# Turning the negative row maxima to rows in two pieces of 64 rows, and new orders of jobs

**Trace summary.** The page is one execution under the profiler, slowest core; times in us unless marked ns, Lnnn a source line. Parts: engine busy times, 40 slices in busy tenths (PEclk is TensorE's granted clock), DMA queues, the critical chain, the costliest instruction groups (busy, mean ns, idle before and its releaser), DMA issues.

```text
span 281.3 us, 6590 instructions; the slowest of 8 cores (276.4 to 281.3 us)
## 1 busy us (share of the span) xinstructions
PE 270.3 (96%) x2158; PEld 118.4 (42%) x2158; DVE 248.5 (88%) x814; ACT 197.9 (70%) x418; POOL 159.8 (57%) x250
## 2 busy tenths in 40 slices
PE   8999999999999898999999999999999999999976
PEld 3635443435443142334433334344244323554564
DVE  6759999989999898998999999999999999556791
ACT  2214238684678967978889998998989789789311
POOL 5109338643575268638327574862066597898951
PEclk9899999999999999999999999999999999999999
DMA  7925665740315974275470522317214263013004
GB/s 149 289 89 142 156 175 171 179 129 23 96 39 143 253 160 113 75 149 155 125 188 10 141 82 59 79 41 183 49 40 143 36 180 69 21 23 94 2 0 150
DMA packets 30162, 30.95 MB, mean 110 GB/s; under 512 B 7598, under 2 KB 25006, under 8 KB 30128
## 3 DMA queue, kind: packets, MB, share of 16 engines
q1 hardware_dynamic: 29168, 29.79, 41.8%
q10 hardware_dynamic: 960, 0.74, 0.9%
HBM read 18.08 MB, written 10.60 MB: 102 GB/s over the span
## 4 chain that ended last, share of the span: by engine, by line
PE 72%; DVE 9%; DMA 6%; SPq 4%; ACT 3%; issue 3%; POOL 2%; ACTq 0%; POOLq 0%; DVEq 0%
PE ps_out L733 19%; PE ps_max L687 14%; PE ps_exp L705 10%; PE ps_exp L780 5%; PE ps_max L790 5%; DVE scratch L1198 3%; PE ps_exp L938 3%; ACT probs L1033 3%; DMA q_stack<-qk_parts 3%; PE ps_exp L819 2%; DMA hT_c<-in_wmod 2%; PE ps_exp L744 2%; PE ps_out L952 2%; PE ps_max L832 1%; DMA o_rden<-reciprocals 1%
## 5 line engine op out<-in xcount | busy, mean ns | idle before, releaser
L1033 ACT ACTIVATE probs<-ps_exp 128x512 f32<-128x512 f32 (+2 forms) x320 | 154.0, 566 | 21.5 <-PE ps_exp L705 19.6
L1198 DVE CUSTOM_DVE_ANT_0 scratch<-ps_max,causal 128x128 bf16<-128x128 f32 (+3 forms) x256 | 110.3, 483 | 2.9 <-PE ps_max L687 2.1
L687 PE MATMUL ps_max<-k_stack,q_stack 62*128 62x512 f16 (+3 forms) x384 | 85.2, 328 | 2.7 <-DMA q_stack<-qk_parts 0.9
L1202 DVE TENSOR_REDUCE mx_low<-ps_max 128x1 f32<-128x512 f32 x128 | 80.6, 680 | 2.9 <-PE ps_max L687 2.7
L733 PE MATMUL ps_out<-probs,v_ones 128*32 128x512 f32 (+3 forms) x768 | 76.9, 483 | 0.6 <-POOL probs L1447 0.5
L705 PE MATMUL ps_exp<-q_stack,k_stack 64*128 64x512 f16 (+3 forms) x384 | 75.8, 327 | 1.1 <-issue 1.1
L1447 POOL TENSOR_SCALAR_AFFINE_SELECT probs<-probs 128x512 f32<-128x512 f32 x64 | 40.1, 635 | 40.1 <-ACT probs L1033 38.6
L687 PEld LDWEIGHTS ps_max<-k_stack,q_stack 62*128 62x128 f16 x384 | 25.9, 93 | 58.3 <-DVE mx L1198 24.2
L705 PEld LDWEIGHTS ps_exp<-q_stack,k_stack 64*128 64x128 f16 x384 | 24.6, 94 | 32.3 <-ACT probs L1033 17.9
L733 PEld LDWEIGHTS ps_out<-probs,v_ones 128*32 128x32 f32 x768 | 17.1, 108 | 21.6 <-issue 10.8
L1198 DVE DVE_READ_ACCUMULATOR2_ANT mx<- 128x1 f32 x256 | 20.8, 81 | 0.0
(11 more groups left out here) (131 smaller groups left out, 318.7 us busy)
## 6 DMA issues: line engine op xcount, KB each, us to landing
qk_parts<-stage SPq DMA_DIRECT2D x36, 128.0 KB, 2.6
outputs<-o_raw SPq DMA_DIRECT2D x14, 256.0 KB, 3.6
xa<-in_x SPq DMA_DIRECT2D x6, 512.0 KB, 5.5
q_stack<-qk_parts SPq DMA_DIRECT2D x12, 192.0 KB, 4.1
k_stack<-qk_parts SPq DMA_DIRECT2D x12, 192.0 KB, 4.5
w<-in_w SPq DMA_DIRECT2D x2, 1024.0 KB, 7.7
o_num<-outputs SPq DMA_DIRECT2D x14, 128.0 KB, 3.5
o_rden<-reciprocals SPq DMA_DIRECT2D x14, 128.0 KB, 3.7
```

Source lines behind the costliest of these rows:

```text
L687: last = nc.tensor.matmul(dve_bank("M", i)[:, at:at + width], q_stack[rows, p % Q_RING, e, P * t:P * t + P], k_stack[rows, 4 * b + g, e, H ...
L1033: nc.scalar.activation(probs[:, n % RING, at:4:2, 0:width] if heads > 1 else probs[:, n % RING, at, 0:width], act_bank("E", i)[:, 0:heads ...
L1198: ins = nc.vector.tensor_tensor_reduce(scratch[:, DVE_BANK[DVE_SLOT["M", i]], at:at + width], bank[:, at:at + width], causal[:, HALF - wid ...
L1202: ins = nc.vector.tensor_reduce(mx_low[:, p % 2, x, evens[0], t:t + 1], bank[:, 0:width], AX_X, ALU.max)
```

**Old kernel.**

| | before |
|---|---|
| time, median of 3 runs (lowest to highest) | 284.49 us (281.38 to 307.78) |
| time of the profiled execution | 283.06 us |
| its span, slowest core | 281.3 us (cores 276.4 to 281.3) |
| TensorE busy (PE) | 270.3 us, 96% |
| VectorE busy (DVE) | 248.5 us, 88% |
| ScalarE busy (ACT) | 197.9 us, 70% |
| GpSimd busy (POOL) | 159.8 us, 57% |
| mean granted TensorE clock | 0.994 to 1.000 |
| TensorE's share of the chain that ended last | 72% |

**Computes.**

```python
h = layernorm(x) * (1 + ca) + sa
Q, K, V = split_heads(h @ WQ.T), split_heads(h @ WK.T), split_heads(h @ WV.T)
scores = where(causal, Q @ K.T / sqrt(16), NEG)
m = max(scores, axis=-1, keepdims=True)
e = exp(scores - m)
attn = e / sum(e, axis=-1, keepdims=True)
x = x + ga * (join_heads(attn @ V) @ WO.T)
h = layernorm(x) * (1 + cb) + sb
x = x + gb * ((h @ W1.T + b1) @ W2.T + b2)
```

**Modification.** The tile that holds the split maxima is 128 columns wide in place of 32; columns 32 to 127 are zeros, written once by VectorE. The single matmul of 128 rows and 32 columns against a 128x128 identity becomes two of 64 rows and 128 columns, each against its own 64x64 block of the identity. The first writes columns 0 to 63 of the bank and the second columns 64 to 127; the second waits for the end of the first. In the order of TensorE's jobs an `r` now stands for one piece, and other jobs may stand between the two. The orders of all five engines are new (three are cut here).

```diff
--- before.py
+++ after.py
@@ -96,42 +96,43 @@
 EXP_END = [sum(len(exp_slots(i)) for i in range(n + 1)) for n in range(STEPS)]
 
 PE_ORDER = """
-GvMMMvMaMMvMMMMaMMvMMMMrmMMMMEEEMqMMqMMEEqqMMMVrEMEEMqMMqMEMMEEvMMEvMMEMEEVMEEMrVVEEMMMEvMEvMMqE
-MMqMMEVMEEEMMEMMEaMEEMVrMEVVEMMMPMMEMPMEMMVMMEEVEEEMMMPMEMMPMEMaMrEEMMVVMMEEMEVMEMEqqMEMEMEVMEME
-aEMEMVEEMMVqMMqEMEMVEMMEMEVEMEEEMMVMMEEaMEMVEMMEMEvvMMVrMEMEqMMqMEMEVEMEMVMEEMVEMEMqMMqEMMEvEMME
-vMMEMVMMEEMEEMqMMqEMEMVMMVMEEEMMvvMMMEEEVrEMMEMEqqMEMEVMMEEwwEEMMVEEEMEMVVEMEMwwEEMMqqEMEMEMVMEE
-MEMrVMEEMEMqqMMEMVMEEEMEVMEMEEMVEMEMVMEEMMEEVVMrEMbEMEMMErVMEMEEEMVMEEMMEEMVEEMMEEMVMMEEEMVMEMEc
-MEEMVrMEEMVEMMEVMEMEvMEMvMMEEVMEEMEEMVMEEMVEMEMrMEVMEEEMEMVMEEMEEMVEMMEVEMEMVMEEMEEcMMEMVEMEMEMr
-VEMMEVVEMEEMEffMMEVMMEEEEMMEEMVEMEMVVMMEEEMVEMEMMEVMEMEEMVEMMEEEMffrMEEEMEMVMEEEEMMVMEEMEEMVMEEM
-MEMEMEMVVMEEMEEMVMEEMwwEEMEMEVMMEEwwEMEMrVEMMEEEVMMEVEEMMEEMVEMVVMEMEEEMVEMEMEMEVEMEEMMVEMMEEEMV
-EMEMEccEVrwEEEEwwwEEEEVVVEEEfffEEEEVVEEEfEEzEEEzEEVEEEEVEEEVVVzVczcwwwwfffTfTffffKKKKK
+GvMMMvaMMMvMMMMaMMvMMMrMrmMMMEEMMqMMqMEEMqqEMEMMEVrMMrqMMqMEMEMEvMEvMEMEMEEMVEMEMVVEErMMvMEMErvM
+MqEMMqMMEVMEEEMMEMaMEMEEMVrMEVVMMrEMPMEMMPMMMEVMEMEVEEEMMMPEMMMPMEMaMrEMrEMVVMMEEEMVMEEMqqMEMEME
+VEMEMaEMEMVVMEMEqMMqMEEMVMEMEEMVMEEEEMMVMMEEaMEMVMEMMEvvMrMErEMVMEMEEqMMqMEMVMEEMEMVEMVEMMEqMMqM
+EMEvEMMEvMMVMEMEEMEMqMMqEMEMVMMVEMMEEMvvMMMEEEVrEMrMEMEqqMEMEVMMEEwwMEEMVEEEMEMVVEMEMwwEMEMqqEME
+MMEVMEEMEMrVrEMEMEMqqMEEMMEVMEMEVMEMEVMEEMEMVMEEMMEEVVMEMrrbEMEMEMrrVMEEMMEEVMEEEMEMMVEMMEEEMVME
+MEMEVMEMEcMEEMVrEMrEMVEMMEVMEMEvEMMvMMEEVMMEEEMEVEMEMVEMEMrMErVMEEEMEMVMEEMEEMVEMMEVEEMMVMEEcMME
+MEEMVMEEMEMrVEMrMEVVEMEEMEffMEMVMEEEMEMMEEMVMEEMVVMEEMEMVEMMEEMVMEEEMMVMEEEEMMffrMErEEMEMVMEEEEM
+MVMMEEEEMVMMEEMEMEEMVMVMEEMEEMVMEEMwwEEEMMEVEMMEwwrEMEMrVEMMEEEVEMMVEEMMEEMVEMVVEMMEEEMVMEEMEEMV
+MEEEMMVEMMEEEMVMEEMEccwrEErVEEEwwwEEEEVVVEEEfffEEEEVVEEEfEEzEEEzEEVEEEEVEEEVVVzVczcwwwwfffTfTfff
+fKKKKK
 """
 ACT_ORDER = """
...
 """
 DVE_ORDER = """
...
 """
 POOL_ORDER = """
...
 """
 SP_ORDER = """
-dxWdWndWnssqWlnUgxopWnisonsopuRlpqiRsoguiujRnpjsuiojqjpslsnssillonqupqouUsnnuiojnsuppnoipnqliuoj
-opnjiujpojiOijpnuiuoRojpujpnuiijOjO
+xWdddnWWnssqlnxgopWUWunisonsoplRpqRosijugRnpiosuijqjjpsulsnssllonqquipouUsnnuinojupnspoipunqlioj
+pnujjiopOojiijpnouijjuRoupnupiijOjO
 """
 
 
 
-PIECES = {"q": 2, "v": 2, "P": 2, "w": 2, "f": 2}
+PIECES = {"q": 2, "v": 2, "P": 2, "w": 2, "f": 2, "r": 2}
 FIRST_ITEM = {"a": 2, "q": 4, "m": 1}
 TO_ACT = "EraqvcPTG"
 TO_DVE = "Mwfmbz"
@@ -294,7 +295,7 @@
         rstd = sb("rstd", [P, 2, HT])
         mx = sb("mx", [P, 2, 2, 2, HT])
         mx_low = sb("mx_low", [P, 2, 2, 2, HT])
-        nmax = sb("nmax", [P, 2, 2, 16], F16)
+        nmax = sb("nmax", [P, 2, P], F16)
         nmax_rows = sb("nmax_rows", [32, 2, P], F16)
         neg_mean = sb("neg_mean", [P, HT])
         c_sb = sb("c_sb", [P, DH, B])
@@ -403,7 +404,7 @@
         qk_stored = [sem(f"qk_stored{i}") for i in range(4)]
         keys_loaded = [sem(f"keys_loaded{i}") for i in range(8)]
         queries_loaded = [sem(f"queries_loaded{i}") for i in range(8)]
-        mx_joined, nmax_step = (sem(n) for n in ("mx_joined", "nmax_step"))
+        mx_joined, nmax_step, nmax_cleared, first_rows = (sem(n) for n in ("mx_joined", "nmax_step", "nmax_cleared", "first_rows"))
         nmax_loaded = [sem(f"nmax_loaded{i}") for i in range(2)]
         masked, pv_done, o_copied = (sem(n) for n in ("masked", "pv_done", "o_copied"))
         num_moved = [[sem(f"num_moved{i}_{k}") for k in range(2)] for i in range(GROUPS)]
@@ -894,11 +895,16 @@
                 if t == 1:
                     last.then_inc(dve_filled, 1)
 
-            def maxima_to_rows(p):
-                pe.wait_ge(nmax_step, 3 * p + 3)
-                take_act_bank("r", p)
-                nc.tensor.matmul(act_bank("r", p)[0:32, 0:P], nmax[:, p % 2].rearrange("p k c -> p (k c)"),
-                                 ident_half[:, :], start=True, stop=True).then_inc(act_filled, 1)
+            def maxima_to_rows(p, x):
+                rows = slice(64 * x, 64 * x + 64)
+                if x == 0:
+                    pe.wait_ge(nmax_cleared, 1)
+                    pe.wait_ge(nmax_step, 3 * p + 3)
+                    take_act_bank("r", p)
+                else:
+                    pe.wait_ge(first_rows, p + 1)
+                nc.tensor.matmul(act_bank("r", p)[:, rows], nmax[rows, p % 2, :], ident_half[rows, rows], start=True, stop=True
+                                 ).then_inc(act_filled if x else first_rows, 1)
 
             def modulation(norm, fill):
 
@@ -984,7 +990,7 @@
                 elif job == "V":
                     values(item)
                 elif job == "r":
-                    maxima_to_rows(item)
+                    maxima_to_rows(item, piece)
                 elif job == "a":
                     transpose_a(item)
                 elif job == "q":
@@ -1358,6 +1364,7 @@
 
             nc.vector.memset(scratch[:, 0, :], 0.0).then_inc(warm_ready, 1)
             nc.vector.memset(unit_rows[:, :], MAX_UNIT).then_inc(rows_set, 1)
+            nc.vector.memset(nmax[:, :, :].bitcast(F32), 0.0).then_inc(nmax_cleared, 1)
 
             nc.vector.memset(q_stack[:, 0:4].rearrange("p g e s -> p (g e s)").bitcast(F32), 0.0).then_inc(queries_zeroed, 1)
             dve.wait_ge(cexp_done, 1)
@@ -1457,11 +1464,13 @@
                 whole = mx[:, p % 2].rearrange("p x e t -> p (x e t)")
                 nc.gpsimd.tensor_scalar(whole, whole, -1.0 / MAX_UNIT, 0.0, ALU.mult, ALU.add).then_inc(nmax_step, 1)
                 pool.wait_ge(nmax_step, 3 * p + 1)
+                if p == 0:
+                    pool.wait_ge(nmax_cleared, 1)
                 if p >= 2:
                     pool.wait_ge(act_filled, filled_for_act("r", p - 2))
-                nc.gpsimd.tensor_copy(nmax[:, p % 2, 0, :], whole).then_inc(nmax_step, 1)
+                nc.gpsimd.tensor_copy(nmax[:, p % 2, 0:16], whole).then_inc(nmax_step, 1)
                 pool.wait_ge(nmax_step, 3 * p + 2)
-                nc.gpsimd.tensor_tensor(nmax[:, p % 2, 1, :], whole, nmax[:, p % 2, 0, :], ALU.subtract
+                nc.gpsimd.tensor_tensor(nmax[:, p % 2, 16:32], whole, nmax[:, p % 2, 0:16], ALU.subtract
                                         ).then_inc(nmax_step, 1)
 
             def inverse_root(s, half, tiles=(0, HT), i=0):
```

More of the change, by code:

```diff
@@ L108 @@
+MEEEMMVEMMEEEMVMEEMEccwrEErVEEEwwwEEEEVVVEEEfffEEEEVVEEEfEEzEEEzEEVEEEEVEEEVVVzVczcwwwwfffTfTfff
+fKKKKK
 """
 ACT_ORDER = """
-dXXXHdXXXHdXXXXXhXXXXXhXXXXXXXXXXXXXXXXXhXoXXXXXXXXXXXoXXXXhHXXXXXXXXXXXXXHoXXXXXXXXXXXXXXXXXhoX
-XXXXXXXXHXXXXXXXXXXXXhHXXXXXXXXXhXXohXXXXXXXXXXhXXXXXXXXXXXXXXXXXXhXXXXXXXoXXXXXXXXXXXXXXhXXXXXX
-XhXXXXXXXXXoXXXXXXXXXXXXXXXXXXXXXXXXXXXXXXXoXXXXXXXXXXXXXXXoXXXXXXXXXXXXXXXoXXXXXXXXXXXXoXXXXXXX
+dXXXHdXXXHdXXXXXhXXXXXhXXXXXXXXXXXXXXXXXXhoXXXXXXXXXXXoXXHXXhXXXXXXXXXXXXXHoXXXXXXXXXXXXXXXXXhoX
@@ L113 @@
+XXXXXXXXHXXXXXXXXXXXXXhHXXXXXXXXhXXXohXXXXXXXXXhXXXXXXXXXXXXXXXXXhXXXXXXXXoXXXXXXXXXXXXXXhXXXXXX
+XXhXXXXXXXXXoXXXXXXXXXXXXXXXXXXXXXXXXXXXXXoXXXXXXXXXXXXXXXXoXXXXXXXXXXXXXXoXXXXXXXXXXXXXoXXXXXXX
 XXoXXXXXXXXXXXXXXXXXXXXXXXXXXXXXXXXoXXXXXXXXXXXXXXXXXXXXXXXXXoXXXXXXXXXXXXXXXXXXXXXXXXXXXXXXXXoX
@@ L116 @@
 DVE_ORDER = """
[L117 to L120, removed]
+BBlFRRRlRRRRRRxRRRxRRxRxRgRXRRRRRRRRRgRRRRRRRRRRRRRRRRRgRRRRRRRRRRRRRRRRRRxRiRRxxRRtRtRRRRRtRRRt
+xRRRnXRRRRRtRRRRRtRRRRRRRRtRRRRRiRRRRRRnRRRRitRRRRRRRRRRRRiRRRRRRRRRRRRRRRRRRRRRRRRRRRnRRRRRRRRR
+RRRRRRRRiynRRRyRRRRRRRRRyRRRRyRRRRRRRRRRRRRRRYRRRRRRRRRRiRRRRRRRRRRRRRRRRRRRRRRRRRRRRRRRRRRRRRin
+RRRRRRRRiRRRRRRRRRRRRRRRRRRRRRRnRiRiRRRRRRRRRRRRRRRRRRRRiRnRRRyRRyRRyiRRRRRyRRRRYRRRRRRRRRRRRRRn
 RiyyRyiyYRRRRRRRSRSCRCRRR
@@ L123 @@
 POOL_ORDER = """
-ZZZZZLZnLWknlIlkknkkNkknkkklkklLnZkILkNkklLZkngkgkkLlllgdnkdlkkklnknkkgklnJOnkkgknkAkkkkklkkkskk
-knskkkkknkkdkkdnkggkkkdJOdknskkksAJOggkgkkkdAsseeYY
+ZZZLnZZWZLknlIlknkkNkknkkZkkllkkLnkILkNkklZLkngkgkkLlllgdnkdkklklnlnkkkknggJOnkkknkkkkkAkklkkskk
+knkskkkknkdkkkdnkggkkkdJOdknskkksAJOggkgkkkdAsseeYY
 """
 SP_ORDER = """
-dxWdWndWnssqWlnUgxopWnisonsopuRlpqiRsoguiujRnpjsuiojqjpslsnssillonqupqouUsnnuiojnsuppnoipnqliuoj
-opnjiujpojiOijpnuiuoRojpujpnuiijOjO
+xWdddnWWnssqlnxgopWUWunisonsoplRpqRosijugRnpiosuijqjjpsulsnssllonqquipouUsnnuinojupnspoipunqlioj
+pnujjiopOojiijpnouijjuRoupnupiijOjO
 """
-PIECES = {"q": 2, "v": 2, "P": 2, "w": 2, "f": 2}
+PIECES = {"q": 2, "v": 2, "P": 2, "w": 2, "f": 2, "r": 2}
 FIRST_ITEM = {"a": 2, "q": 4, "m": 1}
```

**Forecast.** The prediction took TensorE to bound the kernel; -1.5 us (overlap) + 0.6 (second piece) - 0.5 (new orders) = -1.4 us from the profiled 283.06 us gave 281.7 us, with a range of 278.5 to 286.0.

**Outcome.** New time over old: 1.0133, so slower.

The changed kernel is slower by 1.3%: the ratio of its times to those of the kernel before is 1.0133, with a 95% interval of 1.0084 to 1.0183, about 3.7 us. Its six executions took 283.82 to 289.40 us (median 287.95), those of the kernel before had a median of 281.88 us. In three of the six some cores were held back by a lowered clock (their slowest cores at 0.982 to 0.988); the ratio leaves these executions out, and the other three took 283.82 to 287.10 us. The profiled execution took 285.45 us.

A forecast was written before the change was run, and what follows sets the result against it.

The forecast's parts named there:

- TensorE sets the time: Whole kernel: TensorE bounds it where the change acts, busy 270.3 of 281.3 us and hardly idle between first and last pass.
- a gain of 0.5 us from the new orders: Job orders of the engines: a further gain of 0.5 us, since TensorE's little idle time leaves them little.
- 0.6 us back for the wait of the second piece: Turns: 16 more matmuls and waits, up to 0.2 us each in two side-by-side passes, a little for near pairs; 0.6 us.
- a gain of 1.5 us from overlap: The 16 turns: a 64-column piece beside a score of the other half may cost next to nothing; gain 1.5 us.
- a price of the old turn of 0.04 to 0.15 us: Old turn, 225 ns: mostly hidden already, so it costs 0.04 to 0.15 us each, 0.6 to 2.4 us in all.
- The way to the slower side: Maxima to second scores: longer way loses some 0.4 us in 16 passes, 288.5 us; slower by over 2% had chance 0.07.

**Why the prediction was wrong.**

The prediction was 281.7 us, within 278.5 to 286.0, with no change as the likeliest case. Its sum was -1.5 us for overlap (a piece of 64 rows beside scores of the other half of the rows), +0.6 us for the wait of the second piece for the first, and -0.5 us for the new orders of jobs. Measured was 1.3% more than before, 3.7 us, and a median of 287.95 us.

**Cause.** The new orders and the two pieces both cost time, and each was measured alone: the new orders with the single matmul took 1.0087 of the time before, the two pieces with the old orders 1.0131. In the changed kernel the largest part is the start of the new orders. With the first 11 jobs of TensorE, 4 of VectorE and 11 of GpSimd put back, the ratio fell from 1.0133 to 1.0063, and without the pieces the same step took it from 1.0087 to 1.0018, 0.7% both times. The pieces add some 0.5% to the new orders (1.0133 against 1.0087). The intervals of these two overlap, but the median span of the cores at TensorE's full clock shows it too (280.9 against 279.9 us, and 277.8 us before).

**What was right.** TensorE sets the time, and its busy time hardly moved (270.3 to 269.8 us). A piece does overlap with scores of the other half: it starts 0.01 us after such a score, where the single matmul starts 0.31 us after it.

**The step with the largest error: a gain of 0.5 us from the new orders.** They cost 0.9% alone, 2.1 to 2.4 us. The prediction judged them by TensorE's idle time only, and the loss began on the other two engines: VectorE's normalisation, one job later than before, fell under GpSimd's clearing of `k_stack` and `q_stack` and took 3.52 us in place of 2.15, and TensorE, which now had the transposes of its result one job earlier, waited 1.1 us. The low part of `hT_split` was put behind the scaling of the output weights and a clearing on GpSimd, and started at 38.8 us in place of 35.7: another 0.4 us. The swap of the one pair of jobs on VectorE, put alone into the kernel before, made the normalisation as slow as after the change and TensorE about 0.8 us late for most of the kernel.

**The second: 0.6 us back for the wait of the second piece.** The prediction put nearly all of the wait at the two passes where the pieces stand side by side. But the second piece also waits where one or two score jobs stand between: in the pass at 127 us the first piece and two scores start at 126.99 to 127.03 us, and the second piece at 127.25 us. With the two pieces in the old orders TensorE's weight load stood 11 times for the first piece, 2.6 us in all, and the jobs around the 16 turns (a turn is what turns the maxima of a pass into rows) took TensorE 2.7 us longer than before. In the changed kernel the weight load stood 5 times, 1.5 us. The single matmul issued twice in the kernel before shows what the wait does by itself: without it the second starts 0.06 us after the first and the jobs around the turns take 0.4 us longer; with it, 0.31 us and 4.1 us. The Trainium skill, TensorEngine Tiling (Array Packing), "Gotcha 1: PSUM Pressure", says that row tiles can't use the same PSUM bank at once and that software has to synchronise them; here both pieces write one bank, and the synchronisation kept the second at least 0.25 us behind the first. Whether the wait could be dropped was not tried.

**The third: a gain of 1.5 us from overlap.** The prediction had it from a price of the old turn of 0.04 to 0.15 us. One reading behind that was off: in its rows the old turn starts 0.21 us, and not 0.07 us, before the values' matmuls end (240.99 against 240.13 + 1.07 us). So with the old orders there was overlap already, and nothing was saved on balance. In the new orders the pieces did save 0.32 to 0.46 us at each of four turns, some 1.6 us, about the size that was predicted. The wait for the first piece took it back: around the turns the changed kernel and the new orders with the single matmul differ by 0.02 us. That the saving came near 1.5 us is luck, as it came at four turns and not a little at each of 16.

**The way to the slower side** that the prediction named was a longer path from the maxima to the second scores, 0.4 us a pass, with 288.5 us as the time (16 passes of 0.4 us on 281.7 us are 288.1). That it costs time in the changed kernel isn't shown. Signs of it show when the second piece is put far behind the first with the old orders: the ratio was then 1.0155, ScalarE stood 7.3 us for the turns, and TensorE 0.8 us for ScalarE's copies.

**Open.** The pieces' 0.5% in the new orders is not pinned to a line of the trace: around the turns nothing is lost on balance, and 0.8 us is lost elsewhere. What the new orders cost beyond their start is not settled either: 0.2% by the ratio, 1.1 us by the cores at full clock. The whole tile of 128 rows and 128 columns in one matmul cost 1.1 us around the turns with the old orders, and how much of that is in the two pieces is not known. The ratio of the matmul issued twice without a wait (1.0121, from four executions) is larger than its 0.65 us on the cores at full clock.

**What to carry to other kernels.**

By TensorE's timeline a second small matmul is cheap (it starts 0.06 us after the first here), but a semaphore from the first to the second held it for 0.25 to 0.31 us in these traces, also with one or two score jobs between them. With more work between, the cost was gone at six turns and higher at others, and ScalarE, which reads the result in its own order, stood 7.3 us in place of 4.8. When jobs change their order, look at what runs on VectorE and GpSimd at the same time: two neighbours swapped on VectorE cost 1.4 us of VectorE's time because of a clearing on GpSimd, and on a kernel whose TensorE is 96% busy most of the delay in the first 40 us is not given back.

**What the runs showed of the hardware that was not expected.**

- A VectorE instruction of 128x256 float32 from SBUF to SBUF takes 0.41 to 0.45 us alone and 1.11 us when GpSimd has begun to clear 128x1024 float32 (1.09 us): it ends 0.14 us after the clearing. A run of four beside three clearings loses 0.7 us three times.
- A matmul of 64x64 in half precision takes 195 ns, one of 128x128 225 ns: half the size saves 30 ns.
- A matmul that waits for the matmul just ahead starts 0.25 us (64x64) or 0.31 us (128x128) after it, against 0.06 us (128x128) without the wait.
- Behind a score of one half of the rows, a piece of the other half starts 0.01 us after it, and a matmul of all 128 rows 0.31 us after it.
